# Perceiver layer: the two f16 halves of each FFN weight as interleaved pairs instead of two tiles

## What was changed

The function that hands out the places of the two halves gives, for each piece, one area of 128 x 4096 f16 in which the high and the low half of an element stand next to each other, and returns two views with a step of four bytes. Before, it returned two contiguous areas of 128 x 2048 f16 beside each other. All writers (`high`, `low`) and readers (the hidden and output products) take their views from this function. The whole diff:

```diff
     def split_weights(parity, j, k):
-        at = [(((parity * NJ + j) * 2 + k) * 2 + h) * CHUNK for h in range(2)]
-        return [wbuf[:, a:a + CHUNK].rearrange("p (t c) -> p t c", t=4) for a in at]
+        a = ((parity * NJ + j) * 2 + k) * 2 * CHUNK
+        pairs = wbuf[:, a:a + 2 * CHUNK].rearrange("p (t c h) -> p t c h", t=4, h=2)
+        return [pairs[:, :, :, h] for h in range(2)]
```

## What the kernel has to compute

```python
shared = jnp.einsum('td,dh->th', x_flat, shared_w1.T)
shared = jnp.einsum('th,hd->td', jax.nn.silu(shared), shared_w2.T)
gate_logits = x_flat @ gate_w.T
top_k_gates, top_k_idx = jax.lax.top_k(gate_logits, TOP_K)
...
h = jnp.einsum('td,ehd->teh', x_flat, experts_w1)
expert_out = jnp.einsum('teh,edh->ted', jax.nn.silu(h), experts_w2)
selected = jnp.einsum('ted,te->td', expert_out, gates)
return (shared + selected).reshape(B, S, D)
```

## The kernel as it stood

| | |
|---|---|
| time, median of 2 runs | 1,269.9 us (1,267.06 to 1,272.75) |
| span of the profiled execution | 1,264.0 us |
| TensorE (PE) busy | 1,152.7 us, 91% |
| VectorE (DVE) busy | 905.1 us, 72% |
| ScalarE (ACT) busy | 580.7 us, 46% |
| GpSimd (POOL) busy | 123.1 us, 10% |
| attention half / shared network / expert blocks | to about 819 / 858 to 946 / 946 to 1,256 us from the start |
| matmuls with a w1 piece stationary, 128 columns, expert blocks | 3 x 704 |
| matmuls with a w2 piece moving, 512 columns, expert blocks | 3 x 176 |
| low-half splits of 128 x 512 on VectorE, expert blocks | 224 |
| 512-column matmuls of the shared network | 3 x 128 |

### One profiled run, no edit

How to read it: one execution, slowest core, us unless ns; L and a number is a source line. 1 busy time by engine, 2 the same in 40 slices (tenths; PEclk the granted TensorE clock), 3 DMA queues, 4 the chain that set the end, 5 groups by cost and what they waited for, 6 DMA issues and landing times. The chain is left out here.

```text
span 1264.0 us, 23492 instructions
## 1 busy us (share of the span) xinstructions
PE 1152.7 (91%) x8588; PEld 714.7 (57%) x8589; DVE 905.1 (72%) x2239; ACT 580.7 (46%) x977; POOL 123.1 (10%) x147
## 2 busy tenths in 40 slices
PE   2699999999999999999999999869998699988998
PEld 1454565555655555655655655445455477766765
DVE  7876887877877877878878874466787673547472
ACT  3651452551551551552552552244456564546462
POOL 4200100100100100100101000000031021011010
PEclk9899999999999999999999999989998899999999
DMA  8022011021020030030030000031377761627430
GB/s 310 9 87 67 1 70 51 1 86 33 0 99 20 0 109 10 0 117 2 0 119 0 0 2 1 9 158 67 136 297 268 269 246 55 235 100 271 166 135 36
DMA packets 30189, 114.99 MB, mean 91 GB/s; under 512 B 2200, under 2 KB 3224, under 8 KB 20896
## 3 DMA queue, kind: packets, MB, share of 16 engines
q1 hardware_dynamic: 29728, 112.83, 24.6%
q0 software_dynamic: 384, 1.05, 0.2%
HBM read 111.78 MB, written 2.10 MB: 90 GB/s over the span
## 5 line engine op out<-in xcount | busy, mean ns | idle before, releaser
L1221 DVE SCALAR_TENSOR_TENSOR weights_split<-w_f,weights_split 128x512 f16<-128x512 f32 x288 | 178.8, 688 | 22.2 <-ACT weights_split L1118 21.5
L289 ACT ACTIVATE probs_t<-p_tp 128x512 f16<-128x512 f32 (+2 forms) x160 | 70.6, 462 | 248.1 <-PE p_tp L768 247.5
L716 PE MATMUL p_sim<-media_cols_hi,q_keyspace 128*128 128x416 f16 (+1 forms) x512 | 174.4, 341 | 4.6 <-DVE q_keyspace L425 3.0
L718 PE MATMUL p_sim<-media_cols_hi,q_keyspace 128*128 128x416 f16 (+1 forms) x512 | 174.0, 340 | 0.0
L717 PE MATMUL p_sim<-media_cols_lo,q_keyspace 128*128 128x416 f16 (+1 forms) x512 | 173.8, 339 | 0.0
L1118 ACT ACTIVATE weights_split<-w_f 128x2048 f16<-128x2048 f32 x72 | 134.8, 1898 | 20.0 <-DMA w_f<-w 11.1
L716 PE MATMUL p_u_media<-media_rows_hi,probs_t 128*128 128x512 f16 (+1 forms) x312 | 120.2, 385 | 5.3 <-DVE probs_t L425 5.3
L717 PE MATMUL p_u_media<-media_rows_lo,probs_t 128*128 128x512 f16 (+1 forms) x312 | 120.0, 385 | 0.0
L718 PE MATMUL p_u_media<-media_rows_hi,probs_t 128*128 128x512 f16 (+1 forms) x312 | 120.0, 385 | 0.0
L1411 PE MATMUL p_bank<-block_x_hi,weights_split 128*128 128x128 f16 x704 | 119.7, 219 | 0.0
L1412 PE MATMUL p_bank<-block_x_lo,weights_split 128*128 128x128 f16 x704 | 119.6, 219 | 0.0
(11 more groups left out here) (290 smaller groups left out, 2560.5 us busy)
## 6 DMA issues: line engine op xcount, KB each, us to landing
w_f<-w SPq DMA_DIRECT2D x72, 1024.0 KB, 5.2
media_f<-ctx SPq DMA_DIRECT2D x8, 3072.0 KB
media_f<-kv_latents SPq DMA_DIRECT2D x16, 128.0 KB
mask_u<-mask SPq DMA_DIRECT2D x8, 200.1 KB, 10.6
media_f<-ctx SPq DMA_DIRECT2D x8, 130.0 KB
residual<-x SPq DMA_DIRECT2D x1, 1024.0 KB, 5.4
probs_t<-wq SPq DMA_DIRECT2D x1, 1024.0 KB, 11.6
probs<-wk_t SPq DMA_DIRECT2D x1, 1024.0 KB, 13.8
```

Source lines behind the costliest of these rows:

```text
L289: return act.activation(out_, in_, ACT.Copy, scale=scale)
L716: pe.matmul(out_, lhs[0], rhs[0], start=first, stop=False)
L718: return pe.matmul(out_, lhs[1], rhs[0], start=False, stop=last)
L1221: last = dve.scalar_tensor_tensor(lo[:, t, :], wst[k][j % 2][:, t, :], WEIGHT_SCALE, hi[:, t, :], ALU.mult, ALU.subtract)
```

## Expected

The prediction took TensorE to bound the expert stage, busy for 281.46 of 310 us. Every term was put at zero, sum 0 us, give or take 5, giving 1,271 us with a range of 1,262 to 1,305 us.

## On the chip

The kernel now needs 1.4% more time.

The kernel after takes 1,286.45 us (2 runs, 1,285.84 to 1,287.07) against 1,269.9 us before: 16.5 us more, a ratio of 1.0135 with a 95% interval of 1.0098 to 1.0172. On another occasion it took 1,286.42 us beside 1,269.67 us, a ratio of 1.0129 (1.0094 to 1.0164). TensorE's granted clock does not account for it: in that comparison it was 0.966 to 0.973 in the nine runs of the kernel before and 0.967 to 0.971 in the four of the kernel after.

A forecast was written before the change was run, and what follows sets the result against it.

The forecast's parts named there:

- the sum of zero, give or take 5: Whole kernel: every term of the stepped layout put at zero, together 0 us, give or take 5.
- a slower weight load: Hidden product: stepped stationary loads take 141 ns instead of 97, 93 us more if none is hidden, about 1,363 us.
- a VectorE split at double time: Expert stage: 154 us more VectorE work against 129 us idle, costing 25 us or more.
- a split that writes with a four-byte step was put at no cost: Splits on VectorE (688 ns) and ScalarE (1,898 ns): neither gain nor loss, argued from VectorE's 1.3 ns an element.
- TensorE bounds it, and the splits end a wait only now and then: Expert stage: TensorE busy for 281.46 of 310 us, VectorE for 180.88, ScalarE for 171.98, so splits seldom delay TensorE.
- TensorE's reads of weights as the moving operand: Output product: 512-column matmuls start every 220 ns; stepped reads of the weights put at zero.
- The hidden product: Expert blocks, stepped stationary weights: 119.7 us for 704 rounds, with 97 ns f16 loads overlapped; change put at zero.

## Looking back

### Why the prediction was right in its range and wrong in its steps

The forecast was 1,271 us within 1,262 to 1,305 us, with a 73% chance of staying within 2%. The measured 1,286.45 us lies in the range and is 1.3% slower than the 1,269.9 us before, but steps of it failed, and the sum of zero, give or take 5, was off by 16.5 us. That the range held was luck: the only ways to a slower kernel that the prediction named were a slower weight load and a VectorE split at double time, and neither happened.

- **The step that failed: a split that writes with a four-byte step was put at no cost.** For ScalarE's split of a weight piece into its high half, this made most of the 16.5 us. Its instruction for a piece of 128 x 2048 went from 1,898 to 2,500 ns, and the block's own work queued behind it started late. This is the main cause: with the halves contiguous and only a 0.6 us copy more on ScalarE per piece the kernel took 1,282.65 us beside 1,270.59 us, and with the change in place but ScalarE's instruction brought back to 1,927 ns, by leaving out a quarter of the high half, it took 1,276.85 us beside 1,286.42 us. By these two, ScalarE's time is worth 9.6 to 12.1 of the 16.5 us. The prediction named ScalarE's 1,898 ns but gave a reason for no cost only from VectorE's time an element. The Trainium skill, page "ScalarE: Activation LUTs", section "What ACT_TABLE_LOAD costs", has ScalarE at one element a cycle, 0.833 ns, whatever the function. The contiguous instructions agree: a copy of 512 elements took 615 ns and the split of 2,048 took 1,896 ns in the same kernel, so (1,896 - 615) / 1,536 = 0.834 ns an element. The stepped ones do not: with 1,536 elements the split took 1,927 ns and with 2,048 it took 2,500, so (2,500 - 1,927) / 512 = 1.12 ns.
- **"TensorE bounds it, and the splits end a wait only now and then" was read from an average, and failed too.** ScalarE was busy for only 172 of 310 us in the expert stage. But between two activations of a block's hidden part it ran two splits in a row and had 0.71 and 0.41 us to spare before. The 1.2 us more for two splits use that up, and the next activation, its low half on VectorE and TensorE's output product all start late. Before, 21 of the 28 activations in the blocks that split weights waited for TensorE, by 0.2 to 0.8 us; after, none did. The wait of TensorE's matmuls for that low half went from 2.8 to 8.6 us, and that of its weight loads from 4.0 to 13.3 us.
- **TensorE's reads of weights as the moving operand were put at zero and are a smaller term.** The starts of the output product's 512-column matmuls moved from 216 to 226 ns apart, which on 720 such matmuls is some 7 us; with the reads alone stepped the kernel took 1,273.91 us beside 1,270.59 us, so 3.3 us (0.4 to 5.6) reached the end. The Trainium skill, page "SBUF — State Buffer", section "Door 1: The DMA port swizzle (why `[64,N]` ≈ `[32,N]`)", puts how far one can stride for free at 8 elements of bf16, which is as wide as the f16 here. This case does not agree: a step of 2 was nearly but not quite free for the matmuls (379 to 387 ns), and ScalarE's split that writes with it took 602 ns longer; the measurements decide.
- **The hidden product was right.** It was put at zero, and its matmuls stay at 219 ns and 119.6 us with a stepped stationary operand. The strongest way to slower that was named, a weight load of 141 instead of 97 ns, did not happen: it stayed at 98 ns. So the time was lost in a way that was not named.
- **VectorE at double time did not happen either.** Its split rose by 43 ns, 6%, not by 688. The forecast of no cost was wrong here too, but it is small: the extra copy on ScalarE together with stepped reads, with VectorE at its old time, took 1,284.87 us beside 1,270.59 us, 14.3 us more, where the change cost 16.5. VectorE's stepped access was not measured alone, and of some 4 us its share stays open.

### What to carry to other kernels

An engine that is busy for 55% of a stage can still have no slack where it counts. Before an instruction is made longer, look at its engine's timeline between two hand-overs, and compare the idle time just ahead of each hand-over with what is added there: here 0.8 us at most against up to 1.2 us. A new layout is priced for each reader and writer by itself: this one only moves bytes, and it made ScalarE's write 32% longer, VectorE's 6%, TensorE's moving read 2% and its weight load not at all.

### What the runs showed of the hardware that was not expected

- ScalarE, f32 in and f16 out, wrote with a four-byte step at 1.12 ns an element and contiguously at 0.834 ns, a ratio of 1.34. This held whether TensorE read the buffer stepped (2,500 ns) or contiguously (2,488 ns), so how TensorE reads did not set it.
- VectorE's f16 low split with stepped high input and output took 731 ns instead of 688.
- A 512-column f16 matmul with a stepped moving operand showed 387 to 388 ns instead of 379, with or without stepped writes; a stepped stationary operand showed the same 98 ns a load and 219 ns a matmul.
